# The third layer's first recurrence pass moved behind its routing, its shared part and experts written out as pipelines, and expert numbers loaded without a bounds check

## The chip, the core and the metric

The kernel runs on one core of a Trainium2 chip. The core has five engines with a queue each: TensorE (PE in the profile, PEld its weight loads), VectorE (DVE), ScalarE (ACT), GpSimd (POOL) and SyncE (SP), which here only starts transfers. They run apart from each other and meet at semaphores. The metric is the device time of one execution in microseconds; lower is better.

## What is computed

Four layers follow each other on 4 x 512 tokens of width 128. Each has a sequence part s and a feed-forward part g of the same normalised input, and joins them:

```python
xn = _layernorm(x, axis=-1)
s = _L2_attn_ref(xn, ...)            # third layer: a gated recurrence, three passes
g = _silu(_L2_ffn_ref(xn, ...))      # third layer: shared part + 2 of 16 experts
x = x + s * g
```

The change touches the third layer (L2) and one line that the second (L1) uses too. A pass of the third layer's recurrence is a layer normalisation, one product with 128 x 256 weights, two gates and a scan over 512 steps, and its input is added to its output:

```python
xn = layernorm(inp, ln_gamma[l], ln_beta[l])
gh = jnp.einsum('bsd,de->bse', xn, W[l]) + b[l]
gate, hidden = jnp.split(gh, 2, axis=2)
out = mingru_scan(gate, hidden, h_prev)
inp = out + inp                      # next pass
```

The third layer's feed-forward part routes each token to two of 16 experts and adds a shared part:

```python
h = jax.nn.silu(x @ wg) * (x @ wu)   # expert: 128 -> 64 -> 128
acc = acc + cw[:, None] * (h @ wd)
shared = jax.nn.silu(x @ Sg) * (x @ Su) @ Sd      # 128 -> 256 -> 128
out = expert_out + jax.nn.sigmoid(x @ shared_gate_w) * shared
```

The second layer has 8 experts of 128 -> 512 -> 128, again two for each token, and a softmax attention as its s.

## The kernel before

Each engine has a hand-written program (`block.tensor`, `block.vector` and so on) that calls one function after another; the order in those programs and the semaphores are the whole schedule. Tokens stand in 16 tiles of 128 (4 batches, b, of 512). The big tiles of all layers lie in one region of SBUF, `arena`; what the products write is `banks`, the eight PSUM banks.

**Routing and rows.** `routing_vector` (DVE) finds each token's two experts, its two places in the list of rows sorted by expert (`slots`), and the expert of each of the list's row tiles (`tile_expert`, 40 row tiles in the second layer, 48 in the third). `send_rows` (POOL, L803) writes the tokens' rows to their places in a buffer in HBM, 32 indirect transfers of one token tile each. When all have landed, SP loads the buffer back by groups of four row tiles; the experts write their outputs to a second buffer; `fetch_rows` (POOL, L813) brings each token's two output rows back, 32 indirect transfers again.

**Expert numbers.** `experts_of` (L1690) loads a number of entries of `tile_expert` into registers of one engine, with a check that each lies between 0 and the last expert. The second layer's experts call it on PE, ACT and DVE at the head of each of two loop passes over 20 row tiles; the third layer's call it on PE at the head of each of three loop passes over 16. In the second layer ACT copies a row tile's weights (L1782) and its turned rows (L1777), PE multiplies (L1718 up, L1725 down).

**Third layer.** In the programs the order is: normalisation, routing, shared part, input copies for the recurrence (`gru_input_vector`), experts, recurrence, join.
- The shared part loops over the batches: products with the two halves of the weights (L2004), the sigmoid on ACT (L2019), two multiplies on DVE (L2026, L2027), the down product (L2009), the weighting (L2029). One set of banks and buffers serves all four.
- The experts loop three times over four groups of four row tiles. In a loop pass all four groups take each step before any takes the next: turning the rows (L2054), copies (L2081), up (L2060), sigmoid (L2086), two multiplies (L2099, L2100), turning the hidden values (L2067), copies (L2089), down (L2072), output copies (L2105), stores (L2111).
- A pass of the recurrence: means (L1850), centring (L1893), squares (L1927, ACT), variances (L1854), reciprocal roots on POOL (L1960), spreading them over the partitions (L1861), normalising (L1901), affine (L1931, ACT), gate products (L1867, L1868), three sigmoids for each batch (L1937 to L1939, ACT), the candidate (L1908, L1909), then product, scan and sum (L1915 to L1917). POOL fetches 16 blocks of rows in each of the first two passes. The third pass also holds the gate's work: L964 before the normalising, L970 and L972 behind it, L975 behind the candidates.

ACT's functions come in tables, and the compiler puts a table load in front of a function whose table is not in place.

Of the kernel before, what the change touches and what calls it, by code (L numbers as in the profile page):

```python
# [129 lines left out]
def build(nc, a, out, scratch):  # L130
    ctx = ExitStack()
    with ctx:
# [656 lines left out]
        rows_back = [sem(f"rows_back{n}") for n in range(3)]  # L789
        rows_stored = [sem(f"rows_stored{n}") for n in range(3)]  # L790

        def send_rows(pool, layer):
            if layer == 0:
                pool.wait_ge(rows_zeroed, 16)
            else:
                pool.wait_ge(scratch_filled, SCRATCH_FILLED)
            for k in range(1 if layer == 0 else 2):
                if layer > 0 and k == 0:
                    pool.wait_ge(route_first, layer)
                else:  # L800
                    pool.wait_ge(route_slots, layer + 1)
                for t in range(TILES):
                    pool.indirect_dma_start(  # L803
                        out=rows_in[layer], out_offset=bass.IndirectOffsetOnAxis(ap=slots[:, k, t:t + 1].bitcast(U32), axis=0),
                        in_=xn[:, t, :], in_offset=None).then_inc(rows_sent[layer], 16)

        def fetch_rows(pool, layer, stores):

            pool.wait_ge(rows_stored[layer], 16 * stores)
            for k in range(1 if layer == 0 else 2):  # L810
                for t in range(TILES):
# [4 lines left out]
                        .then_inc(rows_back[layer], 16)  # L816
# [144 lines left out]
        def gate_first_vector(dve, step, layer):  # L961
            dve.wait_ge(rows_back[layer], 16 * TILES * (1 if layer == 0 else 2))
# [3 lines left out]
        def gate_second_vector(dve, step, layer):  # L966
            rows = fetched[layer]
            if layer == 2:

                step(dve.tensor_tensor(rows[:, 0, :, :], rows[:, 0, :, :], g_out[:, :, :], ALU.add))  # L970
            other = xn[:, :, :] if layer == 0 else rows[:, 1, :, :]
# [716 lines left out]
        def experts_of(eng, layer, first, count):  # L1688

            _, values = nc.values_load_multi_w_load_instructions(  # L1690
                tile_expert[0:1, layer - 1, bass.ds(first, count)], engines=[eng.engine], min_val=0, max_val=EXPERTS[layer] - 1)
# [127 lines left out]
        gru_w = gr("gru_w", [P, 2, P])  # L1819
        gru_p = gr("gru_p", [P, 5])  # L1820
        gru_vars = gr("gru_vars", [P, BATCH, BT])
        gru_rstds = gr("gru_rstds", [P, BATCH, BT])
# [20 lines left out]
        def gru_tensor(pe):  # L1843

            pe.wait_ge(f2_out, 4 + 12)
            with pe.Fori(0, 3) as l:
                for b in range(BATCH):

                    pe.wait_ge(gru_out, BATCH * l + b + 1)
                    pe.matmul(banks[:, b, :], inv_d[:, :], gru_in[:, b, :], start=True, stop=True).then_inc(gru_mean, 1)  # L1850
                for b in range(BATCH):
                    pe.wait_ge(gru_squared, BATCH * l + b + 1)
                    for t in range(BT):
                        ins = pe.matmul(banks[:, 4 + b, t:t + 1], spread[:, b, t * P:(t + 1) * P], inv_d[:, 0:1],  # L1854
                                        start=True, stop=True)
                    ins.then_inc(gru_var, 1)
                for b in range(BATCH):

                    pe.wait_ge(gru_rstd, BATCH * l + b + 1)
                    for t in range(BT):  # L1860
                        ins = pe.matmul(banks[:, 4 + b, t * P:(t + 1) * P], bcast(gru_rstds[:, b, t:t + 1], (P, P)), C["ident"],  # L1861
                                        start=True, stop=True)
                    ins.then_inc(gru_spread, 1)
                pe.wait_ge(gru_set, l + 1)
                for b in range(BATCH):
                    pe.wait_ge(gru_affine, BATCH * l + b + 1)
                    pe.matmul(banks[:, b, :], gru_w[:, 0, :], centred[:, b, :], start=True, stop=True)  # L1867
                    pe.matmul(banks[:, 4 + b, :], gru_w[:, 1, :], centred[:, b, :], start=True, stop=True).then_inc(gru_gates, 1)  # L1868
# [13 lines left out]
        def gru_vector(dve, step):  # L1882
            dve.wait_ge(gru_out, BATCH)
            with step.loop(2, 3 * BATCH) as l:
                gru_pass_vector(dve, step, l)
            gru_pass_vector(dve, step, 2)
            gate_silu_vector(dve, step, 2)

        def gru_pass_vector(dve, step, l):
            last = isinstance(l, int)  # L1890
# [11 lines left out]
            if last:  # L1902
                gate_second_vector(dve, step, 2)
# [7 lines left out]
            if last:  # L1911
                gate_sum_vector(dve, 2)
# [10 lines left out]
        def gru_scalar(act):  # L1923
            with act.Fori(0, 3) as l:
                for b in range(BATCH):
                    act.wait_ge(gru_centred, BATCH * l + b + 1)
                    act.activation(spread[:, b, :], centred[:, b, :], ACT.Square).then_inc(gru_squared, 1)  # L1927
                act.wait_ge(gru_set, l + 1)
                for b in range(BATCH):
                    act.wait_ge(gru_normed, BATCH * l + b + 1)  # L1930
                    act.activation(centred[:, b, :], centred[:, b, :], ACT.Identity, bias=gru_p[:, 1:2], scale=gru_p[:, 0:1])\  # L1931
                        .then_inc(gru_affine, 1)

                act.wait_ge(rows_stored[2], 16 * 12)
                for b in range(BATCH):
                    act.wait_ge(gru_gates, BATCH * l + b + 1)
                    act.activation(z_gate[:, b, :], banks[:, b, :], ACT.Sigmoid, bias=gru_p[:, 2:3])  # L1937
                    act.activation(keep_gate[:, b, :], banks[:, b, :], ACT.Sigmoid, bias=gru_p[:, 4:5], scale=-1.0)
                    act.activation(hid_sig[:, b, :], banks[:, 4 + b, :], ACT.Sigmoid, bias=gru_p[:, 3:4]).then_inc(gru_sig, 1)  # L1939
# [10 lines left out]
        def gru_gpsimd(pool, step):  # L1950

            fetches = fetch_rows(pool, 2, 12)
            for l in range(3):
                if l > 0:

                    pool.wait_ge(gru_cand, BATCH * l)
                    gru_weights_gpsimd(pool, step, l)
                for b in range(BATCH):
                    pool.wait_ge(gru_var_eps, BATCH * l + b + 1)
                    pool.tensor_tensor(gru_rstds[:, b, :], gru_vars[:, b, :], minus_half[:, 0:BT], ALU.pow)\  # L1960
                        .then_inc(gru_rstd, 1)
                for _ in range((16, 16, 0)[l]):
                    next(fetches)
# [10 lines left out]
        f2 = Region(0, LATE)  # L1974
        sh_sig = f2("sh_sig", [P, 2, SEQ])
        sh_h = f2("sh_h", [P, 2, SEQ])
        rows4b = f2("rows4b", [P, 4, 4, D])
        rowsTb = f2("rowsTb", [P, 4, 4, P])
        gu_sig = f2("gu_sig", [P, 4, 4, F2])
        hid2 = f2("hid2", [P, 4, 4, 2 * F2])  # L1980
        hidT2 = f2("hidT2", [P, 4, 4, P])
        out4b = f2("out4b", [P, 4, 4, D])
# [16 lines left out]
        def shared_tensor(pe):  # L1999
            pe.wait_ge(f2_weights, 16 * 6)  # L2000
            with pe.Fori(0, BATCH) as b:
                for c in range(2):
                    for n in (c, 2 + c):
                        ins = pe.matmul(banks[:, n, :], shared_w[:, n, :], xnT[:, bass.ds(b * SEQ, SEQ)], start=True, stop=True)  # L2004
                    ins.then_inc(sh_up, 1)
                pe.wait_ge(sh_hidden, 2 * b + 2)
                for t in range(BT):
                    for c in range(2):
                        ins = pe.matmul(banks[:, 4, t * D:(t + 1) * D], sh_h[:, c, t * P:(t + 1) * P], shared_d[:, c, :],  # L2009
                                        start=(c == 0), stop=(c == 1))  # L2010
                ins.then_inc(sh_down, 1)
            pe.wait_ge(sh_added, BATCH)

        def shared_scalar(act):
            act.activation(shared_sig, shared_logit[:, :], ACT.Sigmoid).then_inc(route_exp, 1)
            with act.Fori(0, BATCH) as b:
                for c in range(2):
                    act.wait_ge(sh_up, 2 * b + c + 1)
                    act.activation(sh_sig[:, c, :], banks[:, c, :], ACT.Sigmoid).then_inc(sh_sigmoid, 1)  # L2019

        def shared_vector(dve, step):
            dve.wait_ge(route_exp, 4)
            with step.loop(BATCH, 2) as b:
                for c in range(2):
                    dve.wait_ge(sh_sigmoid, 2 * b + c + 1)
                    step(dve.tensor_tensor(sh_h[:, c, :], banks[:, c, :], sh_sig[:, c, :], ALU.mult))  # L2026
                    dve.tensor_tensor(sh_h[:, c, :], banks[:, 2 + c, :], sh_h[:, c, :], ALU.mult).then_inc(sh_hidden, 1)  # L2027
                dve.wait_ge(sh_down, b + 1)
                dve.tensor_tensor(g_out[:, bass.ds(b * BT, BT), :], banks[:, 4, :].rearrange("p (t d) -> p t d", d=D),  # L2029
                                  bcast(shared_sig[:, bass.ds(b * BT, BT)].unsqueeze(2), (P, BT, D)), ALU.mult)\  # L2030
# [4 lines left out]
        def experts2_sync(sp):  # L2035
            sp.wait_ge(rows_sent[2], 16 * TILES * 2)
            with sp.Fori(0, PASSES[2]) as i:
                for n in range(4):
                    row = sp.snap((4 * i + n) * 4 * P)
# [414 lines left out]
```

## Time and profile before

| | before |
|---|---|
| median of 3 runs | 1037.15 us (1035.66 to 1038.23) |
| the profiled execution | 1037.08 us |
| its span in the profile | 1035.4 us |
| PE busy | 771.9 us (75%) |
| DVE busy | 649.3 us (63%) |
| ACT busy | 429.3 us (41%) |
| POOL busy | 313.2 us (30%) |

All positions below are microseconds from the span's start. The shares of busy time are means over stages with different limits, so the stages have to be read one by one: a row of the chain gives a start, a duration and what the end was waiting for there; a row of the timeline gives one instruction, or several merged, and in brackets the idle time of its engine ahead of it and what ended it.

### The profile page before, as it was taken

Reading aid. Unit: us, or ns where it says so; the run is one execution under the profiler, and the core shown is the slowest. Engines: PE = TensorE matmul, PEld = TensorE weight load, DVE = VectorE, ACT = ScalarE, POOL = GpSimd, SP = SyncE. Lnnn points to the kernel's source line nnn. Section 1 sums busy time; section 2 is a strip of 40 time slices with the busy share of each in tenths; the row PEclk is TensorE's granted clock in tenths of the full one; section 3 lists DMA queues with packets and bytes.
Section 4 is the critical chain, followed back from the end, with each engine's and each line's share of the span. In section 5 each row is a group of like instructions: output and inputs, shape, how many; then the busy total and the mean of one; then the engine's idle time right before and its main releaser. Section 6 shows DMA issues by size and latency. Waiting matters only on the chain.

```text
span 1035.4 us, 18648 instructions
## 1 busy us (share of the span) xinstructions
PE 771.9 (75%) x6144; PEld 519.6 (50%) x6145; DVE 649.3 (63%) x1119; ACT 429.3 (41%) x938; POOL 313.2 (30%) x454
## 2 busy tenths in 40 slices
PE   3868877345097888999975556879753799999984
PEld 3446444243057887555545336756332565555432
DVE  3612566767672434788754642455787878888678
ACT  3312222151025464676755103342344117777653
POOL 2511444425710102454201471176512021111001
PEclk9889999757668989999985777995675959999998
DMA  9944000002740301333150014220420362222001
GB/s 337 326 134 128 16 13 13 13 16 76 261 99 22 99 22 43 80 81 80 43 113 0 31 51 140 68 65 25 111 79 16 146 170 57 56 55 55 3 0 41
DMA packets 73457, 82.42 MB, mean 80 GB/s; under 512 B 11200, under 2 KB 57024, under 8 KB 73152
## 3 DMA queue, kind: packets, MB, share of 16 engines
q1 hardware_dynamic: 65888, 64.22, 21.5%
q0 software_dynamic: 7520, 17.58, 5.8%
q8 instruction: 27, 0.44, 0.2%
q14 instruction: 22, 0.18, 0.1%
HBM read 47.30 MB, written 34.08 MB: 79 GB/s over the span
## 4 chain that ended last, share of the span: by engine, by line
PE 54%; DVE 23%; issue 8%; POOL 5%; ACT 5%; DMA 3%; ACTq 1%; SPq 1%; DVEq 0%; POOLq 0%
PE banks L1389 7%; PE banks L1342 6%; PE banks L1314 5%; POOL rows_in L803 4%; PE banks L1718 4%; PE banks L1725 3%; PE banks L628 2%; PE banks L889 2%; PE banks L1319 2%; PE banks L373 2%; PE banks L1861 2%; PE banks L1364 2%; PE banks L1854 2%; PE banks L2160 2%; DVE arena L1916 1%
## 5 line engine op out<-in xcount | busy, mean ns | idle before, releaser
L1505 DVE TENSOR_REDUCE arena<-banks 128x1 f32<-128x384 f32 (+3 forms) x352 | 206.1, 637 | 53.2 <-PE banks L1322 50.0
L1599 ACT ACTIVATE arena<-banks 128x512 f32<-128x512 f32 x320 | 177.0, 598 | 82.2 <-PE banks L1364 73.2
L1314 PE MATMUL banks<-arena 56*128 56x384 bf16 (+3 forms) x512 | 134.4, 328 | 28.1 <-DMA arena<-k_rows 26.0
L1342 PE MATMUL banks<-arena 56*128 56x384 bf16 (+3 forms) x512 | 121.5, 308 | 8.3 <-ACT arena L1599 5.6
L803 POOL DMA_INDIRECT rows_in<-xn,slots x80 | 83.7, 1046 | 78.6 <-DVE slots L756 38.9
L1319 PE MATMUL banks<-masks 64*128 64x128 bf16 (+2 forms) x352 | 92.3, 262 | 0.0
L813 POOL DMA_INDIRECT arena<-rows_out,slots x80 | 82.1, 1027 | 22.4 <-issue 22.1
L1389 PE MATMUL banks<-arena 128*18 128x512 f32 (+3 forms) x1024 | 88.4, 440 | 0.0
L1364 PE MATMUL banks<-masks 64*128 64x256 bf16 (+1 forms) x320 | 80.6, 252 | 0.0
L1342 PEld LDWEIGHTS banks<-arena 56*128 56x128 bf16 x512 | 42.0, 94 | 67.0 <-ACT arena L1599 50.5
L1322 PE MATMUL banks<-masks 64*128 64x64 bf16 (+2 forms) x352 | 75.2, 214 | 0.0
L1361 PE MATMUL banks<-masks 64*128 64x128 bf16 (+1 forms) x320 | 67.6, 211 | 0.0
L1314 PEld LDWEIGHTS banks<-arena 56*128 56x128 bf16 x512 | 43.5, 101 | 40.9 <-DMA arena<-k_rows 26.2
L1759 DVE TENSOR_TENSOR arena<-banks,arena 128x512 f32<-128x512 f32 x40 | 27.7, 692 | 56.8 <-PE banks L1718 56.8
L1718 PE MATMUL banks<-arena 128*128 128x128 f32 x320 | 45.9, 292 | 14.1 <-ACT arena L1782 14.1
L1265 POOL CAST arena<-arena 128x16 bf16<-128x16 f32 x32 | 6.3, 197 | 164.8 <-DVE arena L1505 162.4
L1718 PEld LDWEIGHTS banks<-arena 128*128 128x128 f32 x320 | 42.6, 208 | 14.6 <-ACT arena L1782 14.6
L245 POOL TENSOR_TENSOR rstd<-var,minus_half 128x4 f32<-128x4 f32 x16 | 18.0, 1126 | 101.2 <-DVE var L180 101.2
L253 PE MATMUL banks<-const,xn 128*128 128x128 f32 x64 | 17.7, 432 | 40.1 <-ACT xn L218 25.9
L1322 PEld LDWEIGHTS banks<-masks 64*128 64x128 bf16 x352 | 36.8, 104 | 12.4 <-issue 7.6
L1725 PE MATMUL banks<-arena 128*128 x320 | 41.9, 276 | 0.0
L373 PE MATMUL banks<-arena 128*128 128x512 f32 x64 | 37.6, 717 | 1.8 <-ACT arena L548 1.1
(292 smaller groups left out, 1694.2 us busy)
## 6 DMA issues: line engine op xcount, KB each, us to landing
arena<-q_rows SPq DMA_DIRECT2D x32, 224.0 KB
arena<-k_rows SPq DMA_DIRECT2D x32, 224.0 KB
rows_out<-arena POOLq DMA_DIRECT2D x22, 256.0 KB, 3.1
arena<-in_L_ffn_W SPq DMA_DIRECT2D x16, 256.0 KB, 3.2
rows_in<-zeros SPq DMA_DIRECT2D x1, 3072.0 KB, 18.4
q_rows<-arena SPq DMA_DIRECT2D x8, 384.0 KB, 2.4
k_rows<-arena SPq DMA_DIRECT2D x8, 384.0 KB, 3.6
arena<-rows_in SPq DMA_DIRECT2D x12, 256.0 KB, 3.2
```

What stands on the lines that cost most here:

```text
L803: pool.indirect_dma_start(out=rows_in[layer], out_offset=bass.IndirectOffsetOnAxis(ap=slots[:, k, t:t + 1].bitcast(U32), axis=0), in_=xn[: ...
L813: pool.indirect_dma_start(out=fetched[layer][:, k, t, :], out_offset=None, in_=rows_out[layer], in_offset=bass.IndirectOffsetOnAxis(ap=slo ...
L1314: pe.matmul(banks[:, bank, g * length:(g + 1) * length], stack_q[rows_at, h, qt * P:(qt + 1) * P], stack_k[rows_at, h, 0:length], start=(g ...
L1319: pe.matmul(blocks[:, :, length - P:length], ident_half[half, 0, :], later_half[half, 0, 0:heads, :], start=False, stop=False)
L1322: pe.matmul(blocks[:, :, length - P // 2:length], ident_half[half, 1, :], later_half[half, 1, 0:heads, P // 2:P], start=False, stop=True). ...
L1342: pe.matmul(banks[:, bank, col:col + SEQ - kt * P], stack_k[rows_at, h, kt * P:(kt + 1) * P], stack_q[rows_at, h, kt * P:SEQ], start=start ...
L1364: pe.matmul(blocks, ident_half[half, 1, :], earlier_half[half, 1, 0:count, :], start=False, stop=True)\
L1389: ins = pe.matmul(banks[32 * e:32 * e + 2 * (D1 + 1), 7, kt * P:SEQ], v_now[:, slot, kt, e, :], prob[:, e, col:col + SEQ - kt * P], start= ...
L1505: dve.tensor_reduce(neg_max[:, st.t % 2, first:first + heads, qt], banks[:, bank, 0:heads * length].rearrange("p (g l) -> p g l", g=heads) ...
L1599: act.activation(to, scores, ACT.Exp).then_inc(at_exp, 1)
L1718: ins = pe.matmul(banks[:, 1 + k % 4, c * P:(c + 1) * P], w1_now[:, k % 4, c * P:(c + 1) * P], rowsT[:, k // 4 % 2, k % 4, :], start=True, ...
L1725: ins = pe.matmul(banks[:, 5 + k // 4 % 2, (k % 4) * D:(k % 4 + 1) * D], hidT[:, k % 4, c * P:(c + 1) * P], w2_all[:, bass.ds(experts[k], ...
```

## The change

- `experts_of` passes a reason to leave the check of the loaded numbers out. All engines and both layers that call it are meant.
- The recurrence's passes are functions of their own. Pass 0 stands directly behind the routing in all programs, the other two behind the experts. On POOL it is interleaved with the sends: pass 0's weights, five sends, the four reciprocal roots, 27 sends.
- The shared part comes after pass 0. It is written out: two sets of banks and buffers, the products of one half ahead of the multiplies of the other; the gate function is one function on ACT (Silu), so DVE has one multiply.
- The experts are written out as 12 groups. PE's order is up of one group, turning the rows of the group after next, down of the group before, turning the hidden values. The hidden values of four row tiles are turned in two steps and copied in two halves; all outputs have a place of their own, so no store is waited for. Silu is again whole on ACT.
- ACT waits for the last store before passes 1 and 2, not before the sigmoids. POOL fetches 3 blocks of rows before pass 1's roots, 21 behind them, 8 behind pass 2's; the first and the second rows of the tokens have a semaphore each. In pass 2 the gate's L970 and L972 stand behind the candidates.

```diff
             _, values = nc.values_load_multi_w_load_instructions(
-                tile_expert[...], engines=[eng.engine], min_val=0, max_val=EXPERTS[layer] - 1)
+                tile_expert[...], engines=[eng.engine], min_val=0, max_val=EXPERTS[layer] - 1,
+                skip_runtime_bounds_check_because="routing_vector holds each number between 0 and the last expert")
...
+        def gru_rest_tensor(pe):
+            pe.wait_ge(f2_out, GROUPS2)
+            with pe.Fori(1, 3) as l:
+                gru_pass_tensor(pe, l)
...
-            if last:
-                gate_second_vector(dve, step, 2)
             for b in range(BATCH):
                 dve.wait_ge(gru_sig, BATCH * l + b + 1)
...
             if last:
+                gate_second_vector(dve, step, 2)
                 gate_sum_vector(dve, 2)
...
-                act.wait_ge(rows_stored[2], 16 * 12)
...
+        def gru_rest_scalar(act):
+            act.wait_ge(rows_stored[2], 16 * 12)
+            with act.Fori(1, 3) as l:
+                gru_pass_scalar(act, l)
             gate_scalar(act, 2)
...
+        def gru_first_gpsimd(pool, step, sends):
+            gru_weights_gpsimd(pool, step, 0)
+            for _ in range(5):
+                next(sends)
+            gru_rstds_gpsimd(pool, 0)
+            for _ in sends:
+                pass
+        def gru_rest_gpsimd(pool, step):
+            fetches = fetch_rows(pool, 2, 12)
+            pool.wait_ge(gru_cand, BATCH)
+            gru_weights_gpsimd(pool, step, 1)
+            for _ in range(3):
+                next(fetches)
+            gru_rstds_gpsimd(pool, 1)
+            for _ in range(21):
+                next(fetches)
...
+            pe.wait_ge(gru_out, 2 * BATCH)
+            up(0, 0)
+            for b in range(BATCH):
+                up(b, 1)
+                if b + 1 < BATCH:
+                    up(b + 1, 0)
+                down(b)
...
-                    act.activation(sh_sig[:, c, :], banks[:, c, :], ACT.Sigmoid).then_inc(sh_sigmoid, 1)
+                    act.activation(sh_sig[:, c, :], banks[:, 2 * c, :], ACT.Silu).then_inc(sh_sigmoid, 1)
...
+            load_experts(0)
+            turn_rows(0)
+            turn_rows(1)
+            for g in range(GROUPS2):
+                up(g)
+                if g + 2 < GROUPS2:
+                    turn_rows(g + 2)
+                if g > 0:
+                    down(g - 1)
+                if g % 4 == 2 and g + 2 < GROUPS2:
+                    load_experts(g // 4 + 1)
+                if g == 0:
+                    pe.wait_ge(sh_added, BATCH)
+                turn_hidden(g)
+            down(GROUPS2 - 1)
...
             routing_tensor(pe, 2)
+            gru_pass_tensor(pe, 0)
             shared_tensor(pe)
             experts2_tensor(pe)
-            gru_tensor(pe)
+            gru_rest_tensor(pe)
```

What this does to the order on three engines follows, word for word from the listing of the instructions. First ACT at the head of a loop pass of the second layer's experts: `L1690` and `L1694` are the line of `experts_of`, `ISA` stands for instructions on registers. Before:

```order
L1772 ISA
L1690 TENSOR_LOAD tile_expert
L1690 ISA x40
L1782 ISA
L1782 ACTIVATE arena<-arena 128x512
L1776 ISA
L1777 ACTIVATE arena<-banks 128x512
```

Now:

```order
L1777 ISA
L1694 TENSOR_LOAD tile_expert
L1787 ISA
L1787 ACTIVATE arena<-arena 128x512
L1781 ISA
L1782 ACTIVATE arena<-banks 128x512
```

Nothing has moved; the 40 register instructions behind the load, two for each of 20 numbers, are gone.

POOL in the third layer, from the last normalisation (L245) to the reciprocal roots of pass 1 (L1960); DMA `rows_in<-xn,slots` are the sends, DMA `arena<-rows_out,slots` the fetches. Before:

```order
L245 TENSOR_TENSOR rstd<-var,minus_half 128x4 x4
L803 DMA rows_in<-xn,slots 6144x128 x32
L1946 COPY arena<-arena 128x256
L1947 COPY arena<-arena 128x4
L1948 TENSOR_TENSOR arena<-zeros,arena 128x1
L2108 UNCONDITIONAL_BRANCH
```

Now:

```order
L245 TENSOR_TENSOR rstd<-var,minus_half 128x4 x4
L1953 COPY arena<-arena 128x256
L1954 COPY arena<-arena 128x4
L1955 TENSOR_TENSOR arena<-zeros,arena 128x1
L804 DMA rows_in<-xn,slots 6144x128 x5
L1960 TENSOR_TENSOR arena<-arena,minus_half 128x4 x4
L804 DMA rows_in<-xn,slots 6144x128 x27
L2188 DMA rows_out<-arena 128x4x128 x12
```

Pass 0's weights (L1953 to L1955) and roots (L1960) have moved from behind the sends into them.

DVE in the last pass of the recurrence, from the normalising (L1901, now L1907) to the first scan. Before:

```order
L1901 TENSOR_TENSOR arena<-arena,banks 128x512 x4
L970 TENSOR_TENSOR arena<-arena,g_out 128x2048
L972 TENSOR_TENSOR g_out<-arena,weights 128x2048
L1908 TENSOR_SCALAR arena<-banks,arena 128x512
L1909 SCALAR_TENSOR_TENSOR arena<-arena 128x512
```

Now, from the last candidate on:

```order
L1912 TENSOR_SCALAR arena<-banks,arena 128x512
L1913 SCALAR_TENSOR_TENSOR arena<-arena 128x512
L972 TENSOR_TENSOR arena<-arena,g_out 128x2048
L976 TENSOR_TENSOR g_out<-arena,weights 128x2048
L979 TENSOR_TENSOR g_out<-g_out,arena 128x2048
L1920 TENSOR_TENSOR arena<-arena 128x512
```

The two products over all 2048 columns (L970 and L972, now L972 and L976) have moved from between normalising and candidates to between candidates and scans.

## Rows read from the trace of the kernel before

**Rows 1.** Timeline: start, duration, engine, line, operation. End of the third layer's routing.

```profile
582.08 0.19 DVE L769 CAST tile_expert<-tile_sum 128x48 int32<-128x48 f32 x1
```

**Rows 2.** Chain that ended last: start, duration, what. Third layer, 540 to 830.

```profile
618.01 0.96 POOL rows_in L803
619.28 2.23 DMA rows_in<-xn,slots
...
655.65 4.17 issue
...
673.60 3.70 PE banks L1850 x8
...
680.88 5.19 PE banks L1861 x32
...
706.56 0.70 DVE arena L1917
707.31 2.08 PE banks L1850 x2
...
732.64 0.70 DVE arena L1915
...
742.39 0.70 DVE arena L1917
...
758.09 2.21 DVE arena L970
...
770.50 0.61 DVE arena L1915
...
780.16 0.69 DVE arena L1917
```

**Rows 3.** Chain, second layer's experts, 295 to 430.

```profile
315.44 0.58 ACT arena L1777
...
317.45 3.78 PE banks L1718 x16
...
323.94 0.89 PE banks L1718 x8
...
356.04 1.82 ACTq L1690
...
365.06 3.77 PE banks L1718 x16
```

**Rows 4.** Line L1690, 305 to 320: queue, instruction, count: ns, first to last start.

```profile
L1690 ACTq FUSED_REGOPS  x20: 147/147/168, 310.0 to 314.6; - x20
...
L1690 PEldq SEQ_ASSERT  x20: 18/18/28, 311.6 to 317.2; - x20
...
L1690 PEldq TENSOR_LOAD <-tile_expert x1: 1554/1554/1554, 309.8 to 309.8; - x1
```

**Rows 5.** Busy time by stretch; behind POOL the granted clock, DMA share and GB/s.

```profile
310.00:315.00 5.00, 0.28 (x3) 0.04 (x1) 0.00 (x0) 0.10 (x1) 0.00 (x0) 0.69 0.20 59
```

**Rows 6.** Timeline, a table load on ACT in the second layer's join.

```profile
529.42 1.28 ACT L980 ACT_TABLE_LOAD   x1
530.71 1.91 ACT L980 ACTIVATE xn<-g_out 128x2048 f32<-128x2048 f32 x1
```

**Rows 7.** Timeline, shared part: a down step and the next batch's products.

```profile
603.53 2.05 PE L2009 MATMUL banks<-arena 128*128 128x128 f32 x16 [2.14 <-DVE arena L2027]
...
605.42 3.60 PE L2004 MATMUL banks<-xnT,arena 128*128 x8
```

**Rows 8.** Timeline, experts' second loop pass: up and turning the hidden values.

```profile
646.21 3.82 PE L2060 MATMUL banks<-arena 128*128 x32
...
649.86 2.21 PE L2067 MATMUL banks<-const,arena 128*128 128x128 f32 x16
```

**Rows 9.** Page, DMA issues: count, KB each, us from issue to landing.

```profile
rows_out<-arena POOLq DMA_DIRECT2D x22, 256.0 KB, 3.1
```

**Rows 10.** Timeline, pass 1 of the recurrence, the first candidate.

```profile
726.04 0.75 DVE L1908 TENSOR_SCALAR arena<-banks,arena 128x512 f32<-128x512 f32 x1 [2.97 <-ACT arena L1939]
```

More of the change, by code:

```diff
@@ L1690, in experts_of @@
             _, values = nc.values_load_multi_w_load_instructions(
-                tile_expert[0:1, layer - 1, bass.ds(first, count)], engines=[eng.engine], min_val=0, max_val=EXPERTS[layer] - 1)
+                tile_expert[0:1, layer - 1, bass.ds(first, count)], engines=[eng.engine], min_val=0, max_val=EXPERTS[layer] - 1,
+                skip_runtime_bounds_check_because="routing_vector holds each number between 0 and the last expert")
             return values
@@ L1880, in gru_input_vector, with gru_rest_vector, gru_pass_vector @@
                 dve.tensor_copy(gru_in[:, b, :], xnT[:, b * SEQ:(b + 1) * SEQ]).then_inc(gru_out, 1)
[L1882 to L1886, printed above, removed]
+        def gru_rest_vector(dve, step):
+            gru_pass_vector(dve, step, 1, last=False)
+            gru_pass_vector(dve, step, 2, last=True)
             gate_silu_vector(dve, step, 2)
-        def gru_pass_vector(dve, step, l):
-            last = isinstance(l, int)
+        def gru_pass_vector(dve, step, l, last):
             for b in range(BATCH):
@@ L1999, in shared_tensor, with up @@
         def shared_tensor(pe):
[L2000 to L2005, printed above, removed]
+            def up(b, c):
+                k = 2 * b + c
+                if k >= 2:
+                    pe.wait_ge(sh_hidden, k - 1)
+                for n in range(2):
+                    pe.matmul(banks[:, 2 * c + n, :], shared_w[:, 2 * n + c, :], xnT[:, b * SEQ:(b + 1) * SEQ], start=True, stop=True)\
+                        .then_inc(sh_up, 1)
@@ L2017, in shared_scalar @@
                 for c in range(2):
-                    act.wait_ge(sh_up, 2 * b + c + 1)
-                    act.activation(sh_sig[:, c, :], banks[:, c, :], ACT.Sigmoid).then_inc(sh_sigmoid, 1)
-        def shared_vector(dve, step):
-            dve.wait_ge(route_exp, 4)
[L2023 to L2027, printed above, removed]
+                    k = 2 * b + c
@@ L2118, in build @@
+        def experts2_gpsimd(pool):
+            for g in range(GROUPS2):
+                pool.wait_ge(f2_out, g + 1)
+                pool.dma_start(rows_out[2][g * 4 * P:(g + 1) * 4 * P, :].rearrange("(j p) d -> p j d", p=P),
+                               out2[:, g, :, :]).then_inc(rows_stored[2], 16)
         f3w = Region(LATE)
@@ L2272, in _ @@
             pool.wait_ge(const_loaded, 16)
-            send_rows(pool, 0)
+            for _ in send_rows(pool, 0):
+                pass
             experts0_gpsimd(pool)
@@ L2277, in _ @@
             set_stacks(pool, 0)
-            send_rows(pool, 1)
+            for _ in send_rows(pool, 1):
+                pass
             project_gpsimd(pool, 0)
```

307 lines of the change are left out of this document (165 added, 142 removed).

## The prediction

> **What bounds the kernel now.** I began with the page's chain of work that ended last, where PE holds more than half of the span, and then read that chain in order of time through the two stages that the diff touches. The reader is to look there for two things: which engine each piece stands on, and where "issue" stands, time in which an engine waits for nothing that the profile shows.
>
> The **third layer** runs from the end of its routing (DVE L769, 582.08 + 0.19 = 582.27, [rows 1]) to the last instruction of the recurrence (L1917, 780.16 + 0.69 = 780.85, [rows 2]). Its chain has three parts. First POOL sends 32 blocks of rows, 1.27 us apart; the last one's data lands at 621.5, and all else (shared part, input copies) lies beside that. Then the experts run in three loop passes, with a hole of some 4.2 us named "issue" before the second and the third. Then come three passes of the recurrence, which end at 707.26, 743.09 and 780.85 [rows 2].
>
> The other place is not in the title. The line that loads expert numbers serves the **second** layer too, and the diff drops its bounds check. There the chain runs through ACT's own queue (ACTq L1690), and the products start only at 317.45 and 365.06 in its two loop passes [rows 3]. The line's own view says why: behind one TENSOR_LOAD each of 20 numbers takes a FUSED_REGOPS and a SEQ_ASSERT, on ACT from 310.0 on, on PE until 317.2 [rows 4].
>
> **Second layer.** In the order listing of the changed kernel the TENSOR_LOAD stands alone, on PE, ACT and DVE. First loop pass: ACT's load is done at 310.0, then come a weight copy and the copy of the turned rows (0.58, L1777), to 311.2, and PE may start 0.2 later; PE's own load is done at 309.8 + 1.55 = 311.35. So the products start at 311.4 instead of 317.45: **6.0 us**. Second: the load ends at 356.04 + 1.82 = 357.86, two copies bring 359.1, PE starts at 359.3 instead of 365.06: **5.7 us** [rows 3, 4]. Then the clock. The first 16 products take 3.8 us in either pass, where 8 take 0.89 later [rows 3]; the granted clock falls inside the gap (0.69 over 310 to 315, so 2.4 GHz at first and 1.2 at the end, [rows 5]). With a gap of 1.2 us instead of 7 I take the high level: 3.78 - 1.78 = **2.0 us a pass**. What is late next is PE itself, at 0.89 per 8 products, and the stages behind wait for it, so the gain is passed on. Sum **15.7**; 11.7 with the clock low anyway; nothing if another wait takes the place.
>
> **Third layer, pass 0 of the recurrence under the sends.** It starts at 582.27 with the input copies, the first done 0.4 later. The old pass 0 took 680.88 - 673.60 = 7.3 from its first mean product to the spreading products (L1861), with a warm PE. Here PE has been idle for 10 us, and a mean product then takes 2.08 instead of 0.92 (3.70 for four); I take two such: 582.7 + 7.3 + 2.4 = 592.4. From there to its end the old pass took 707.26 - 680.88 = 26.4 [rows 2]. One table load comes on top, since the sigmoids now follow the exponential: 1.28 by its row, and the next ACTIVATE starts 0.01 behind it [rows 6]; ACT's short wait at that point covers some of it, so 1.0. End: 592.4 + 26.4 + 1.0 = **620**, up to 625 if PE is at the low clock until the spreading.
>
> The Trainium skill speaks against this edit: "ScalarE: Activation LUTs" (What ACT_TABLE_LOAD costs) puts 2.66 us on every switch to another set, a load of 1.28 and a drain of 1.38. The row has the load and no drain, so I stay with the row; what the other would make of the sum is a rival below.
>
> The sends pause meanwhile. Five are out by 586; then POOL waits for the variances and computes four reciprocal roots until about 594; 27 more, at 1.27 and some slowed by DVE, end near 630, some 10 us later than before, and the first rows are in by 636. That is covered: the experts can't start before the shared part is done (next). The cover lasts for 10 us more.
>
> **Shared part.** It was under the sends and now stands alone, on PE: 16 products of 512 columns at 0.90 (3.60 for four) and four down steps at 2.05 are 22.6 at the high clock [rows 7]; 2 for a start at the low one and 1 for the last wait on DVE. The gate function whole on ACT takes away one of two DVE multiplies; both engines work beside PE. **620 to 645.6**; 653 if PE waits 2 us in every batch.
>
> **Experts, 12 groups unrolled.** PE's work for a group by the old rows: up 3.82/4 = 0.96, down taken as the same, four row transposes and two hidden ones at 2.21/16 = 0.14 [rows 8]: 2.75; with waits I take 2.9. ACT has four pieces and DVE two, none longer than a copy of 512 columns (0.58, [rows 3]), so both stay below that. 12 x 2.9 = 35, 2 ahead (first rows turned and copied), 3 behind (hidden copy, down, output), less 1 for two groups without rows to turn: 39. The holes of 4.17 [rows 2] go, as the numbers now cost one load while PE drains. **645.6 to 685**; 681 at 2.6 a group, 698 at 4.
>
> **Passes 1 and 2.** ACT now waits for the last store before its squares (3.1 us from issue, [rows 9]) and then loads a table (1.28). So the squares start 5 us behind the last output, and the variances, half of them at the low clock, end at about 11.5. POOL has its weights, the same store and three fetches before its roots, free at about 7.5, so it is not last. 685 + 11.5 + 26.4 + 1.0 = **724**. Pass 2 took 780.85 - 743.09 = 37.8. Its gate step moves: L970 and its like L972 (2.2 us each) stood in DVE's wait for the sigmoids and now follow the candidates, in front of L975 (the same). From the last normalising step to the first scan it was 770.50 - 758.09 = 12.4 [rows 2]. In pass 1, which has no gate step, DVE waited 2.97 for the sigmoids, from 723.07 [rows 10], and the scans began at 732.64 [rows 2]: 9.6. With the table load and three steps of 2.2 that is 9.6 + 1.0 + 6.7 = 17.3: **4.9 more**. 724 + 37.8 + 4.9 = **766.7** against 780.85: **14.1 less**. The last eight fetches end some 4 us before they are wanted, and the next layer's weights are asked for no later than now.
>
> **Sum.** The profiled execution took 1037.08 (span 1035.4), the median of the runs is 1037.15, so nothing is to be scaled. 1037.1 - 15.7 - 14.1 = **1007**.
>
> **Rivals.** *Low clock and waits in the third layer.* Pass 0 ends at 625 (5), the shared part loses 3, a group takes 3.6 (8): 1007 + 16 = 1023 with all three, 1012 with one. For it: PE falls to the low clock in the old gaps. Against: from 620 to 685 it hardly stops. *The second layer gains nothing*, because the checks only stood in front of another wait: 1007 + 15.7 = 1023. For it: PE and ACT end their checks within 3 us of each other, so one can cover the other. Against: all three engines lose them. *A switch costs its row twice*, for a drain that the one row does not show: four exposed loads at 1.28 more, 1012. That is what the skill's section above says; the trace has one row against it. *Slower: the 12 groups run as a chain.* One group's way through the engines, with 0.6 for each of five pieces on ACT and DVE, is 0.55 + 0.96 + 0.28 + 0.96 on PE, 3.0 beside it and seven hand-overs at 0.2: 7.2. If the two-deep buffers let nothing overlap, 12 x 7.2 = 86 instead of 35: 1058. It decides from 2.9 + 30/12 = 5.4 us a group. Against it: in PE's order other groups' work stands between any two steps of one group.
>
> **Chances.** Forecast as told, 999 to 1015: 0.70. Low clock and waits: 0.15. Second layer nothing: 0.08. Full switches: 0.03. Slower: 0.03. About unchanged, 0.01. A measurement of this kernel tells some 0.3%, 3 us, from no change. The range 999 to 1020 leaves out the dear ends of the second and third case, the slow one and a little below. Faster 0.96, same 0.01, slower 0.03.
>
> **What would show it.** Second layer: no SEQ_ASSERT, products 6 us sooner behind the turned rows, 16 of them in 1.8 us; wrong if they still wait, for ACT or a DMA. Third layer: pass 0 ends near 620 and the sends near 630; the experts' first transposes follow the shared part at once and wait for no DMA; groups 2.9 us apart; some 82 us from the last output to the end of the recurrence; the gate step alone between candidates and scans. Groups 4 us or more apart, or PE waiting for rows at 646, would make the prediction wrong there.

## The result and the profile after

The changed kernel takes 998.25 us in the median (996.25 to 999.24), the kernel before 1036.41: ratio 0.963, interval 0.961 to 0.965. The forecast was 1007 with a range from 999 to 1020, so the gain is 38 us where 30 were forecast. The profiled execution took 996.25 (span 994.6). The page's shares hardly move:

```profile
PE 749.7 (75%) x6120; PEld 502.7 (51%) x6121; DVE 637.9 (64%) x1100; ACT 436.9 (44%) x955; POOL 310.2 (31%) x454
```

**Second layer.** The view of the line that loads expert numbers (now L1694), 300 to 360, answers to [rows 4]; columns as there:

```profile
L1694 ACTq TENSOR_LOAD <-tile_expert x2: 1465/1640/1815, 305.9 to 345.3; - x2
...
L1694 PEldq FUSED_REGOPS  x2: 46/52/57, 307.0 to 346.6; - x2
```

Of 20 pairs of register instructions behind a load none is left; the one FUSED_REGOPS on PE's queue stood there besides. One row of the chain before, not among those ahead of the prediction, and then the chain after (start, duration, what), which answers to [rows 3]:

```profile
308.48 1.46 ACTq L1690
```

```profile
305.85 1.47 ACTq L1694
...
308.95 2.05 PE banks L1723 x16
...
345.31 1.81 ACTq L1694
...
348.50 2.05 PE banks L1723 x16
```

From the load's start to the products it was 317.45 - 308.48 = 8.97 us and is 3.10; in the second loop pass 9.02 and 3.19. The first 16 products take 2.05 instead of 3.78.

**Third layer.** The timeline, three rows: the end of the routing, the last send, and SP's 12 loads of the rows.

```profile
563.22 0.19 DVE L769 CAST tile_expert<-tile_sum 128x48 int32<-128x48 f32 x1
...
610.42 0.96 POOL L804 DMA_INDIRECT rows_in<-xn,slots  x1 [0.30 <-issue]
...
612.66 26.19 SPq L2088 DMA_DIRECT2D arena<-rows_in  x12
```

And the chain, which answers to [rows 2]. L1853 are now the means, L1857 the variances, L1864 the spreading, L1922 a pass's last step, L2030 and L2039 the shared part, L2099 the turning of the experts' rows, L2105 and L2121 their up and down, L988 the gate's product behind the recurrence.

```profile
563.83 5.89 PE banks L1853 x8
569.72 3.47 PE banks L1857 x32
573.18 3.69 PE banks L1864 x32
...
578.45 1.28 ACT L1939
579.75 0.69 ACT arena L1939
...
597.96 0.70 DVE arena L1922
598.80 7.18 PE banks L2030 x12
605.97 1.78 PE banks L2039 x16
607.76 3.44 PE banks L2030 x8
...
634.70 0.89 PE banks L2105 x8
...
637.14 0.89 PE banks L2105 x8
...
638.47 0.89 PE banks L2121 x8
...
641.80 0.81 issue
...
657.13 0.70 DVE arena L2171
...
662.99 6.24 PE banks L1857 x32
669.23 6.07 PE banks L1864 x32
...
696.38 0.70 DVE arena L1922
...
705.82 6.53 PE banks L1864 x32
712.37 0.70 DVE arena L1907
...
723.68 2.30 DVE arena L972
726.01 2.30 DVE g_out L976
728.33 2.29 DVE g_out L979
730.62 0.61 DVE arena L1920
...
740.97 2.21 DVE g_out L988
```

To be seen there: the experts' up products stand 2.44 us apart (634.70 to 637.14) with nothing between them that waits; of the holes of 4.2 us, 0.59 (at 631.24) and 0.81 of "issue" are left; POOL's sends are in no piece of the chain; and variances and spreading of pass 1 take 6.2 and 6.1 where pass 0 takes 3.5 and 3.7.

In stages (us; from L769's end to the last L1922 of pass 0, from there to the turning of the experts' first rows at 622.59, to the last output at 657.83, to the last L1922 of pass 1, and to the start of L988):

| | forecast | after |
|---|---|---|
| second layer, gain from the first load to the join | 15.7 | 16.6 |
| third layer: pass 0 | 37.7 | 35.3 |
| shared part | 25.6 | 23.9 |
| experts | 39.4 | 35.2 |
| pass 1 | 39 | 39.3 |
| pass 2 with the gate | 42.7 | 43.8 |
| third layer in all (before: 198.5) | 184.4 | 177.5 |

What is left of the traces' difference of 40.8 lies where the code is the same: 2.6 ahead of the second layer's load, 0.9 behind the third layer, and 0.4 the other way between the two layers. Such stretches differ from trace to trace in all kernels of this study: that load starts between 305.85 and 308.82, and from L988 to the end of the span it is 253.7 to 257.0. So below, a microsecond or two is read from the length of the third layer (end of L769 to L988, "stage") and not from the runs alone.

### The profile page after: what moved, and what is told of

Same layout as the page of the kernel before. It is cut to its first block, busy times and chain, and to the rows that moved or that the text cites. A ratio compares the mean times of both kernels' runs of the same rounds, so it can differ in the third digit from the quotient of the medians.

```text
span 994.6 us, 17966 instructions
## 1 busy us (share of the span) xinstructions
PE 749.7 (75%) x6120; PEld 502.7 (51%) x6121; DVE 637.9 (64%) x1100; ACT 436.9 (44%) x955; POOL 310.2 (31%) x454
## 4 chain that ended last, share of the span: by engine, by line
PE 57%; DVE 24%; ACT 7%; issue 5%; DMA 3%; POOL 2%; SPq 1%; ACTq 0%; DVEq 0%; POOLq 0%
PE banks L1393 8%; PE banks L1346 6%; PE banks L1318 5%; PE banks L1723 4%; PE banks L1730 3%; PE banks L628 2%; PE banks L891 2%; PE banks L1323 2%; PE banks L373 2%; PE banks L2235 2%; PE banks L1368 2%; PE banks L1857 2%; PE banks L1864 2%; PE banks L2030 2%; DVE arena L1921 1%
## 5 line engine op out<-in xcount | busy, mean ns | idle before, releaser
L815 POOL DMA_INDIRECT arena<-rows_out,slots x80 | 79.8, 998 | 23.4 <-issue 21.6
L1346 PEld LDWEIGHTS banks<-arena 56*128 56x128 bf16 x512 | 41.9, 94 | 67.6 <-ACT arena L1603 51.1
L245 POOL TENSOR_TENSOR rstd<-var,minus_half 128x4 f32<-128x4 f32 x16 | 18.1, 1129 | 97.2 <-DVE var L180 97.2
L1723 PE MATMUL banks<-arena 128*128 128x128 f32 x320 | 42.1, 276 | 2.5 <-ACT arena L1782 2.5
L1730 PE MATMUL banks<-arena 128*128 x320 | 41.9, 276 | 0.0
L1723 PEld LDWEIGHTS banks<-arena 128*128 128x128 f32 x320 | 38.8, 192 | 3.0 <-ACT arena L1787 3.0
L1730 PEld LDWEIGHTS banks<-arena 128*128 128x128 f32 x320 | 38.8, 192 | 0.1
```

Source lines behind the costliest of these rows:

```text
L815: pool.indirect_dma_start(out=fetched[layer][:, k, t, :], out_offset=None, in_=rows_out[layer], in_offset=bass.IndirectOffsetOnAxis(ap=slo ...
L1346: pe.matmul(banks[:, bank, col:col + SEQ - kt * P], stack_k[rows_at, h, kt * P:(kt + 1) * P], stack_q[rows_at, h, kt * P:SEQ], start=start ...
L1723: ins = pe.matmul(banks[:, 1 + k % 4, c * P:(c + 1) * P], w1_now[:, k % 4, c * P:(c + 1) * P], rowsT[:, k // 4 % 2, k % 4, :], start=True, ...
L1730: ins = pe.matmul(banks[:, 5 + k // 4 % 2, (k % 4) * D:(k % 4 + 1) * D], hidT[:, k % 4, c * P:(c + 1) * P], w2_all[:, bass.ds(experts[k], ...
```

## Experiments

Theory: each stage runs at the pace of one engine, PE in shared part and experts, and the forecast put too much work and waiting on it; rivals are named with each run.

| kernel | stage | median | ratio to before, interval |
|---|---|---|---|
| before | 198.5 | 1036.41 | |
| changed | 177.5 | 998.25 | 0.961 to 0.965 |
| before, check left out | 189.3 | 1012.28 | 0.973 to 0.979 |
| changed, check back | 190.7 | 1030.08 | 0.990 to 0.996 |
| changed, pass 0 behind the experts | 192.3 | 1011.48 | 0.971 to 0.978 |
| changed, sigmoid and two multiplies | 174.3 | 998.05 | 0.960 to 0.965 |
| changed, down products twice | 183.9 | 1004.75 | 0.965 to 0.970 |
| changed, store wait later | 174.1 | 997.23 | 0.957 to 0.963 |
| changed, gate's sum ahead | 175.0 | 996.20 | 0.958 to 0.961 |
| changed, PE kept busy | 173.6 | 994.46 | 0.957 to 0.965 |
| changed, ACT's passes written out | 173.1 | 995.25 | 0.958 to 0.963 |
| four edits combined, PE busy ahead of the shared part too | 166.9 | 989.16 | 0.954 to 0.961 |
| and tables early | 167.5 | 989.15 | 0.954 to 0.957 |

**The check alone.**

```diff
-                tile_expert[...], engines=[eng.engine], min_val=0, max_val=EXPERTS[layer] - 1)
+                tile_expert[...], engines=[eng.engine], min_val=0, max_val=EXPERTS[layer] - 1,
+                skip_runtime_bounds_check_because="...")
```

> The kernel before with nothing but the reason to leave the check of the loaded numbers out. Theory A (the forecast's terms for the second layer hold, and what came on top of the forecast is in the third layer): the second layer's products start 5.9 us sooner in each pass and run at the high clock from the start (1.7 each), some 16 us with what follows; in the third layer the two holes of 4.2 us ahead of the second and third loop pass shrink to about 0.7, 7 us; the first load is covered by the sends. 1036.4 - 23 = 1013. Theory B (the extra gain is the second layer's, by more than its trace shows): below 1008. Rival of the forecast (the checks only stood in front of another wait): 1036 in the second layer, 1029 with the holes.

1012.28, as theory A says: 15.9 us in the second layer (load to join 220.9, now 205.1) and 9.2 in the third. The chain of the old loops, the seam between the experts' loop passes (L2073 is down, L2055 turns the next rows):

```profile
619.98 3.57 PE banks L2073 x32
623.56 1.75 PE banks L2055 x16
```

The hole of 4.2 us is gone altogether. These old loops take 646.18 - 610.41 = 35.8 us, the written-out pipelines 35.2.

**The check back in the changed kernel.** The edit above, reversed.

> The changed kernel with the check of the numbers put back, all else as changed. Theory A: 16 us more in the second layer; in the third layer three loads of 16 numbers on PE, where PE now has no wait that could cover them, 16 x 0.29 = 4.6 us each: 14 us. 998 + 30 = 1028. Rival (PE's loads in the third layer are covered by waits for ACT and DVE): 998 + 16 = 1014.

1030.08, so PE's loads are covered by nothing. The chain:

```profile
637.63 3.77 issue
...
652.13 5.87 issue
...
669.60 5.32 issue
```

Three holes instead of two: with the check, the new third layer would have gained 198.5 - 190.7 = 7.8. In the runs the check costs 32 us in the changed kernel (998.25 to 1030.08), more than the 24 it cost in the old one, and all the rest of the change gains only 6 beside it (1036.41 to 1030.08).

**Pass 0 back behind the experts.**

```diff
-            gru_pass_tensor(pe, 0)
             shared_tensor(pe)
             experts2_tensor(pe)
+            gru_pass_tensor(pe, 0)
             gru_rest_tensor(pe)
```

The other engines alike; POOL sends in one piece.

> The changed kernel with the recurrence's pass 0 put back behind the experts, the shared part directly behind the routing, all sends in one piece; pipelines, unrolling and the loads without check stay. Theory A (the order is worth what pass 0 takes less what the sends then leave open): the experts start about 43.5 us behind the routing instead of 59.2 (the sends end 39 behind it), and pass 0's 35.3 us come back behind them: 35.3 - 15.7 = 19.6 more, 1018. Rival (the pipelines and the check carry the whole gain, the order only moves work): within 3 us of 998.

The order is worth 14.8 in the stage and 13 in the runs, not 19.6. The sends are on the chain again and the experts start 42.1 behind the routing (608.42 - 566.3), a little sooner than expected. What I had missed: from the last output to the end of pass 2 the three passes take 113 us there (645.5 to 758.6), while in the changed kernel pass 0 by itself and the other two take 35.3 + 39.3 + 43.8 = 118.4. PE comes warm out of the experts, so pass 0's means take 3.70 there instead of 5.89, and a single table load stands in the three passes (at 660.39, 1.28). The changed kernel has four on the path: ahead of the sigmoids of each pass and ahead of pass 1's squares. Three loads of 1.28 and 2.2 at the means are 6.0, against a difference of 5.4. So this run changes more than the order: by these rows the 13 us are what the order gains less what the three loads cost. Beside the kernel before without the check, all the rest of the change but the order makes the stage 2.9 longer (189.3 to 192.3).

**Sigmoid and a second multiply.**

```diff
-                act.activation(gu_sig[...], gu[:, :, 0:F2], ACT.Silu)
+                act.activation(gu_sig[...], gu[:, :, 0:F2], ACT.Sigmoid)
...
+                step(dve.tensor_tensor(gu_sig[...], gu[:, :, 0:F2], gu_sig[...], ALU.mult))
```

The shared part alike.

> The changed kernel with the gate function of shared part and experts as sigmoid on ACT and a second multiply on DVE, as in the kernel before; the order and the pipelines stay. ACT then keeps one table from pass 0 on, so three loads on the path are gone (the squares' and the sigmoids' in pass 1, the sigmoids' in pass 2). Theory A (shared part and experts are bound by PE, a load costs its row of 1.28): 0.7 more at the end of the shared part, nothing in the experts, 3.8 less for the loads: 995; down to 990 if PE, which then has a shorter pause before pass 1's variances, keeps the high clock. Skill's price (2.66 a switch): 8 less for the loads, 991 without any change of the clock. Rival (DVE's multiply was worth what it takes): 8 x 0.69 in the shared part and 12 x 0.42 in the experts more, 998 + 10.6 - 3.8 = 1005.

The runs can't tell it from the changed kernel. In the stage it is 3.2 shorter, of two parts. The experts are slower: a group's own way is on the chain now, up (L2106), sigmoid, two multiplies, turning the hidden values (L2114), then the next up, 2.72 later:

```profile
636.77 0.91 PE banks L2106 x8
...
637.70 0.39 ACT arena L2159
...
638.11 0.43 DVE arena L2180
...
638.57 0.43 DVE arena L2181
...
639.05 0.44 PE banks L2114 x2
639.49 0.91 PE banks L2106 x8
```

The shared part takes 0.9 more. Passes 1 and 2 are 5.0 and 2.5 shorter without the table loads, two of 1.28 in the one and one in the other; the rest stands in variances and spreading, which take 9.6 instead of 12.3 and 11.7 instead of 13.2, as the low clock lasts less long. So neither theory was whole: the experts do feel the multiply (3.6), and the passes gain more than the loads' rows. Whether the clock follows the loads isn't shown: pass 2's spreading takes 5.1 to 6.6 from run to run.

**Down products twice.**

```diff
-                for j in range(4):
+                for j in (0, 1, 2, 3, 0, 1, 2, 3):
```

> The changed kernel with every down product of the third layer's experts computed twice (the same product again, over the first). Theory A (PE sets the pitch of the groups, 2.44 us of products without a wait): 12 x 0.89 = 10.7 more, 1009. Rival (the pitch is a group's way through the engines, and PE waits in it, as the forecast's 0.15 and its slow case of 5.4 us a group assumed): PE's extra product fills its waits, 0 to 4 more, 998 to 1002.

The chain:

```profile
633.11 0.89 PE banks L2105 x8
634.44 1.79 PE banks L2121 x16
636.45 0.89 PE banks L2105 x8
```

A group takes 3.34 instead of 2.44: 0.90 more for 0.89 of work. PE sets the pitch. The experts take 8.9 more and not 10.7, as the two holes behind the loads are filled, pass 1 is 1.6 shorter and the other parts 0.9 together, so the stage grows by 6.4 only.

**Store wait later.** ACT waits for the last store ahead of pass 1's sigmoids instead of ahead of its squares.

> The changed kernel with ACT's wait for the last store moved from ahead of pass 1's squares to ahead of its sigmoids. The squares then follow the centring, 2.4 us sooner, with their table already loaded, and PE has no pause between the means and the variances of pass 1. Theory A (that pause is where the granted clock falls in pass 1): the pause of 1.25 and the low clock over variances and spreading go (12.1 us from first variance to first gate product, 7.3 in pass 0): 998 - 6 = 992. Rival (the clock falls anyway): 998 - 1.3 = 997. Rival (the load just moves behind the wait, nothing gained): 998.

Half of it: the pause of PE is gone and the stage is 3.4 shorter, but the clock falls all the same. Busy time by stretch, behind POOL the granted clock:

```profile
657.00:663.00 6.00, 5.04 (x24) 2.94 (x22) 3.44 (x5) 2.48 (x5) 2.67 (x7) 1.00 0.29 87
...
665.00:671.00 6.00, 6.00 (x29) 6.00 (x30) 1.66 (x4) 0.81 (x1) 5.49 (x7) 0.50 0.05 12
```

PE was busy from 658.53 on without a pause; the last one ahead of that took 0.96. The clock falls between 664 and 665. That the pause ahead of the variances is where it falls was wrong.

**Gate's sum ahead of the candidates.** L972's product moves up to where DVE waits 4 us for the sigmoids.

> The changed kernel with one of the gate's three steps in pass 2, the sum with the shared part (L972, 2.3 us on DVE), put back ahead of the candidates, where DVE waits 4 us for the sigmoids; the other two stay. Theory A (behind the candidates the step is wholly on the path): 998 - 2.3 = 996. Rival (what DVE gains is lost to POOL's fetches or to the wait for the second rows, which land only then): 998.

2.5 in the stage, 2.0 in the runs: the step had been wholly on the path.

**PE kept busy ahead of pass 2.** The passes 1 and 2 are written out on PE as well, and PE waits for the first candidate of the pass before; the products come from a helper, written out here.

```diff
             for b in range(BATCH):
+                if l == 2:
+                    for _ in range(8 if b == 0 else 1):
+                        pe.matmul(banks[:, 4, :], C["ident"], zeros[:, :], start=True, stop=True)
                 pe.wait_ge(gru_out, BATCH * l + b + 1)
```

> The changed kernel with PE kept busy between pass 1's gate products and pass 2's means by 11 products of 512 columns whose result nobody reads (8 ahead of the first mean, one ahead of each other one); passes 1 and 2 are written out on PE. Theory A (pass 2 runs at 1.2 GHz because PE stands idle under the scans of pass 1): its last mean takes 0.9 instead of 2.1 and variances to gate products 7.3 instead of 13.2; the gate's first step on DVE (2.3, L966) then ends 1.5 later than the spreading: 998 - 5.6 = 992. Rival (the clock is low for the power of other engines or the extra products themselves delay the means): 998 to 1000.

The stage is 3.9 shorter, pass 2 alone 3.3; the runs lie between 990.76, the one profiled, and 1002.53, so by themselves they don't tell it from the changed kernel. Two rows of PE's timeline, variances and spreading of pass 2:

```profile
695.57 4.20 PE L1864 MATMUL banks<-inv_d,arena 128*128 128x1 f32 x32
699.64 6.60 PE L1871 MATMUL banks<-const,arena 128*128 128x128 f32 x32
```

And its busy time by stretch, with the granted clock behind POOL:

```profile
695.00:698.00 3.00, 2.87 (x24) 2.43 (x22) 1.98 (x5) 2.31 (x4) 2.48 (x6) 1.00 0.17 44
699.00:705.00 6.00, 6.00 (x29) 6.00 (x30) 3.73 (x4) 1.62 (x2) 5.38 (x4) 0.50 1.04 301
```

The means and the first variances run at 2.4 GHz, the rest of the variances and the spreading at 1.2, with PE busy throughout from 695.57 on.

**ACT's passes written out.** `gru_pass_scalar(act, 1)` and `(act, 2)` in place of the loop.

> The changed kernel with passes 1 and 2 of the recurrence written out on ACT instead of a loop of two. The squares then need no table of their own and pass 2 keeps the sigmoids' table: of four loads in these passes one is left, at pass 1's sigmoids; the loads ahead of pass 1's squares and pass 2's sigmoids had been on the path. Theory A (a load costs its row, 1.28): 998 - 2.6 = 995.7. Skill's price (2.66 a switch, with a drain): 998 - 5.3 = 993. Rival (more code costs as much as the loads): 998.

Pass 2 is 1.3 shorter, one load's row. Pass 1 is 3.1 shorter: one load, and the clock falls later, so that its variances take 4.8 instead of 6.2.

**Combined, and tables early.**

> The changed kernel with four of the single edits together (store wait behind pass 1's spreading, the gate's sum ahead of the candidates, PE kept busy ahead of pass 2's means, passes written out on ACT) and PE kept busy in the same way by 16 products ahead of the shared part. From the traces of the single edits: 2.9 in pass 1, 2.3 in the gate, 3.3 in pass 2, 1.3 for its table load, and 1.9 at the head of the shared part, whose first 12 products took 7.2 us where 8 take 3.44 later: 998 - 11.7 = 986.5. Rival (the edits gain the same waits twice): 990.

> The combined version, and in passes 0 and 1 a small sigmoid behind the squares, so that the sigmoids' table is loaded while ACT waits for the normalising (3.9 and 7.5 us) and not ahead of the first sigmoid. Theory A (each load on the path costs its 1.28): 986.5 - 2.6 = 984. Skill's price: 986.5 - 5.3 = 981. Rival (ACT's load delays the affine steps or DVE is late next): 986.5.

989.16 and 989.15, some 9 us below the changed kernel; the stage is 10.6 shorter, where the parts had promised 11.7 (the single edits' stages add up to more, as two of them shorten the same variances of pass 1). Tables early adds nothing: pass 0 is 1.1 shorter, but the last rows, which took 3.00 to land, take 4.80. The chain of the combined version says why the rows matter:

```profile
713.00 3.00 DMA arena<-rows_out,slots
716.03 2.30 DVE g_out L973
```

POOL's 32 fetches and 8 roots now follow each other from 659.8 to 714.4 with some 0.3 us between two, and the gate waits 0.68 for the last rows. That is the next bound.

## Why the forecast missed, step by step

- **Second layer: held.** 6.0 and 5.7 forecast, 5.9 and 5.8 measured; 2.0 a pass for the clock, 1.7 measured. The 0.9 beyond the forecast are the turning (0.44 instead of 0.85) and the eight up products behind those 16 (0.89 instead of 0.96), at the high clock too. The rival that the checks hide another wait is out: the check alone gives 15.9 there.
- **Experts: the step that failed.** "With waits I take 2.9", 39 us in all; it was 2.44 and 35.2. Of the 0.46 a group, 0.15 were waits that aren't there, 0.14 the up and down products, and 0.17 the six turnings (0.14 each by the forecast, 0.11 measured). A group's PE work was taken from rows of merged instructions in the old loops [rows 8], and these hold more than work. L2060's ends at 646.21 + 3.82 = 650.03, while the next step starts at 649.86; in L2067's the last four products start at 651.42, right behind a multiply on DVE that ends at 651.37. In the chain after, 0.89 + 0.44 + 0.89 + 0.22 = 2.44. Doubling a product showed that PE sets the pitch. Twelve groups are 5.5 shorter by that; the two gaps behind the loads (groups 3.23 and 3.45 apart, 1.8 more together), which the forecast had at nothing, take some of it back.
- **The holes: right reason, wrong credit.** The forecast has them go because the numbers now cost one load, and so it is; but it books them under the pipelines. The old loops without the check are as fast (35.8). The pipelines take 35.2 in the new order and 37.1 in the old one, so by themselves they gain nothing.
- **Pass 0: 2.5 too long.** The spreading was taken from the old pass 0 with 5.19, [rows 2], where the granted clock was 0.50 over 681 to 683; here the clock was back at 2.4 GHz before it and it took 3.7. The slow means were as forecast, and the sigmoids' table load stood on the path with its 1.28.
- **Shared part: 1.7 too long**, again by merged rows: four products took 3.44 and not 3.60 [rows 7], three of the four down steps 1.78 and not 2.05, 1.5 in all. The start at the low clock was as forecast, the wait for DVE 0.8 where 1 was taken.
- **Sends: held.** The last goes out 47 us behind the routing (forecast 48), and SP starts to load rows 10 us before the experts' first turning (612.66, 622.59).
- **Passes 1 and 2: 1.4 too short.** The gate's three steps stand on the path as told; from the end of the last normalising (L1907) to the first scan's product (L1920) it takes 17.55 where 17.3 were forecast. The other 1.0 is pass 2's spreading, 6.53 where the kernel before had 5.55; since it takes 5.1 to 6.6 from run to run, that much is chance.
- **Rivals.** A chain of 12 groups: out, 2.44 a group. Low clock in the third layer: true of passes 1 and 2, as before the change, not of shared part and experts. A switch that costs twice: the sigmoid starts 0.02 behind its table load (578.45 + 1.28, 579.75), and a load less in pass 2 gives 1.3. The Trainium skill, "ScalarE: Activation LUTs" (What ACT_TABLE_LOAD costs), puts 2.66 on a switch with its drain; in these rows the drain doesn't show.
- **The range.** Its upper end took in part of three dear cases, its lower end only a little of the terms' own. Every stage on PE was rounded up, so they missed to the same side: 2.5 + 1.7 + 4.2 less 1.4 makes 7 us, and with 1 in the second layer 8 of the 9 that were missing.

Put in one after another, the parts split so by the runs: the check 24 us (1036.41 to 1012.28), pipelines, Silu and the gate's new place together nothing (1012.28 without them, 1011.48 with them), the order 13 (to 998.25). In another sequence the shares are others: taken out of the changed kernel the check is worth 32. In the stage, pipelines, Silu and gate cost 2.9: pass 2 is 3.1 longer by the gate's steps (38.7, then 41.9) and the experts 1.3, while they start 2.1 sooner.

Open: why the granted clock falls during the variances of pass 1, and of pass 2 once PE is kept busy ahead of it, while in pass 0 it holds through them. With the check back pass 1 holds it too: there, as in pass 0, it rose from 1.2 to 2.4 GHz during the means just ahead (5.39 instead of 3.69), and the variances took 3.46 instead of 6.24. That the unrolled experts need their form in the new order wasn't tried apart.

## What to carry to other kernels

Look for instructions that no engine's busy time counts: the gain of 24 us came from register checks that stand only as "issue" and as queue rows of one line. Take a step's length for a pipeline from the distance of its starts in the chain, not from a merged row, and add a wait only where a row has one. When several terms are each rounded to the safe side, widen the range to the other side by their sum. A function that saves a multiply can cost as much in tables (here 3.2 us more in the stage, nothing in the runs): look at what follows it on ACT.

## What the runs showed of the hardware

- The granted clock fell from 2.4 to 1.2 GHz while PE was busy, in the middle of the variances (products of one column each): with the store wait later between 664 and 665, where PE had had no pause since 658.53, and with PE kept busy between 698 and 699, where eleven extra products and the means had run from 679.18 on with pauses of 0.34 to 0.60 us between them. Keeping PE busy beforehand made pass 2 3.3 us shorter, but didn't hold the clock through the pass.
- A wide product of two SBUF tiles on DVE holds up POOL. The timeline of the combined version:

```profile
705.68 2.28 DVE L1914 TENSOR_TENSOR arena<-arena,g_out 128x2048 f32<-128x2048 f32 x1
705.79 2.99 POOL L815 DMA_INDIRECT arena<-rows_out,slots  x1 [0.30 <-issue]
709.09 0.94 POOL L815 DMA_INDIRECT arena<-rows_out,slots  x1 [0.30 <-issue]
```

The fetch beside the product takes 2.99 us and ends 0.82 behind it, the next one takes 0.94. In the changed kernel the root beside the gate's first product took 2.98, the three ahead of it 1.0. Not every one is held up: with the gate's sum ahead, a fetch that started 0.01 behind the product took 0.94, and only the next one (1.89) ended 0.81 behind it. A memset of the same 128x2048 (kernel before, 616.64, 1.76 us) left the sends beside it at 0.97.
